# A transposing load in place of PE transposes, for the input of a feed-forward phase

**Profile.** The page is one execution under the profiler, slowest core; times in us unless marked ns, Lnnn a source line. Parts: engine busy times, 40 slices in busy tenths (PEclk is TensorE's granted clock), DMA queues, the critical chain, the costliest instruction groups (busy, mean ns, idle before and its releaser), DMA issues.

```text
span 1741.2 us, 27196 instructions; the slowest of 8 cores (1729.6 to 1741.2 us)
## 1 busy us (share of the span) xinstructions
PE 1575.6 (90%) x9112; PEld 768.5 (44%) x9216; DVE 596.6 (34%) x1413; ACT 571.8 (33%) x1730; POOL 107.9 (6%) x127
## 2 busy tenths in 40 slices
PE   1596795899999996499999999999999999999998
PEld 1243353455555553244444444444444444444443
DVE  2324573567677677311111111121121121121211
ACT  1376483778788775111011011010010110110110
POOL 3101121211111000000000000000000000000000
PEclk9898798999999997799999999999999999999999
DMA  9949999984535523393210400300301201202001
GB/s 185 158 95 119 201 159 175 165 221 135 138 118 140 128 86 98 120 332 141 85 37 1 121 1 13 109 1 25 97 0 47 75 1 55 67 0 73 25 1 49
DMA packets 115558, 165.35 MB, mean 95 GB/s; under 512 B 71648, under 2 KB 71648, under 8 KB 113632
## 3 DMA queue, kind: packets, MB, share of 16 engines
q1 hardware_dynamic: 104288, 136.34, 27.3%
q0 software_dynamic: 11136, 27.27, 12.0%
HBM read 140.51 MB, written 69.21 MB: 120 GB/s over the span
## 4 chain that ended last, share of the span: by engine, by line
PE 57%; DMA 0%; SPq 0%; issue 0%; DVE 0%; DVEq 0%
PE pG L671 19%; PE pU L677 19%; PE pD L690 19%; DMA wgu_s<-d_wgu 0%; SPq L625 0%; DVE yt L722 0%; DVEq L721 0%; SPq L640 0%
## 5 line engine op out<-in xcount | busy, mean ns | idle before, releaser
L702 ACT ACTIVATE sg<-pG 128x512 bf16<-128x512 f32 x192 | 114.7, 598 | 834.6 <-PE pG L671 834.6
L671 PE MATMUL pG<-x2s,wgu_s 128*128 128x512 bf16 x1536 | 364.5, 380 | 14.5 <-DMA wgu_s<-d_wgu 14.5
L677 PE MATMUL pU<-x2s,wgu_s 128*128 128x512 bf16 x1536 | 363.2, 379 | 0.0
L690 PE MATMUL pD<-wd_s,hT 128*128 128x512 bf16 x1504 | 329.8, 379 | 1.7
L714 DVE SCALAR_TENSOR_TENSOR hT<-pU,sg 128x512 bf16<-128x512 f32 x192 | 132.8, 692 | 551.2 <-PE pU L677 551.2
L671 PEld LDWEIGHTS pG<-x2s,wgu_s 128*128 128x128 bf16 x1536 | 150.5, 98 | 196.7 <-issue 16.4
L677 PEld LDWEIGHTS pU<-x2s,wgu_s 128*128 128x128 bf16 x1536 | 150.5, 98 | 181.8 <-issue 1.0
L690 PEld LDWEIGHTS pD<-wd_s,hT 128*128 128x128 bf16 x1536 | 150.3, 98 | 181.2
L433 ACT ACTIVATE A<-pS,nmx 128x128 bf16<-128x128 f32 x512 | 180.3, 379 | 43.7 <-DVE nmx L492 36.8
L296 PE MATMUL pJ<-WvS,xnT 128*128 128x512 bf16 x496 | 127.5, 403 | 45.6 <-ACT Vn L407 35.8
L722 DVE SCALAR_TENSOR_TENSOR yt<-pD,yt 128x512 f32<-128x512 f32 x64 | 44.3, 692 | 287.2 <-PE pD L690 287.2
(11 more groups left out here) (42 smaller groups left out, 853.6 us busy)
## 6 DMA issues: line engine op xcount, KB each, us to landing
xt<-x SPq DMA_DIRECT2D x32, 512.0 KB, 8.5
xr<-x SPq DMA_DIRECT2D x32, 512.0 KB, 5.1
d_x<-xr SPq DMA_DIRECT2D x32, 512.0 KB, 4.7
yt<-d_x SPq DMA_DIRECT2D x32, 512.0 KB, 3.5
y<-yt SPq DMA_DIRECT2D x32, 512.0 KB, 3.7
d_wgu<-wgu POOLq DMA_DIRECT2D x24, 512.0 KB, 12.2
wgu_s<-d_wgu SPq DMA_DIRECT2D x24, 512.0 KB, 17.4
d_V<-Vn SPq DMA_DIRECT2D x64, 128.0 KB, 4.8
```

The lines of the kernel that those rows point to most:

```text
L671: mm = t.matmul(pG[h % 2][:], wgu[:, h, 0, j * 128:(j + 1) * 128], x2[s % 2][:, :, j * 128:(j + 1) * 128], start=(j == 0), stop=(j == 7))
L677: mm = t.matmul(pU[h % 2][:], wgu[:, h, 1, j * 128:(j + 1) * 128], x2[s % 2][:, :, j * 128:(j + 1) * 128], start=(j == 0), stop=(j == 7))
L690: mm = t.matmul(pD[n % 4][:], hT[:, k, tb * 128:(tb + 1) * 128], wds[:, k, half * 512:(half + 1) * 512], start=(k == 0), stop=(k == 23))
L702: a.activation(sg[i % 2][:], pG[i % 2][:], AF.Silu, bias=0.0, scale=DEQ).then_inc(s_silu, 1)
```

**Starting point.**

- time, median of 3 runs: 1743.99 us (1743.45 to 1795.81)
- profiled execution: 1742.74 us, span 1741.2 us on the slowest core
- PE busy: 1575.6 us, 90% of the span
- ScalarE busy: 571.8 us, 33%
- PE transposes into pX: 512 matmuls of 128x128, 219 ns each, between 12.2 and 724 us
- evictions of pX by ScalarE: 32 of kind 1 and 32 of kind 2, 1.01 us each
- first matmul of the feed-forward phase: 739.07 us

**Reference program.**

```python
def attn(x):                       # heads attend to each other within one position
    Q, K, V = ((x @ W.T).reshape(b, s, 16, 64) for W in (Wq, Wk, Wv))
    scores = einsum('bshd,bstd->bsht', Q, K) / 8
    return einsum('bsht,bstd->bshd', softmax(scores), V).reshape(b, s, 1024) @ Wfc.T

def ffn(x):                        # int weights, hidden size 3072
    wg, wu, wd = w_gate / 127, w_up / 127, w_down / 127
    return (silu(x @ wg.T) * (x @ wu.T)) @ wd.T

x = x + attn(layernorm(x))         # this sum is x1
x = x + ffn(layernorm(x))
```

**Modification.** The normalized x1 is stored with its rows as they are, and GpSimd writes it straight into the staging buffer of that store. PE no longer transposes it and ScalarE no longer evicts it, so the tiles of kind 1 have pX and the three xn buffers to themselves. Each stripe of the feed-forward phase is loaded by one transfer of 512x1024 that transposes on its way; the matmuls read the loaded tile with a plain row of 512 columns. The computation is the same.

```diff
--- before.py
+++ after.py
@@ -38,8 +38,7 @@
     d_wgu = nc.dram_tensor("d_wgu", [128, 24, 2, 1024], BF16).ap()
     d_wd = nc.dram_tensor("d_wd", [128, 24, 1024], BF16).ap()
     d_x1 = nc.dram_tensor("d_x1", [S_OWN, DM], F32).ap()
-
-    d_xn2 = nc.dram_tensor("d_xn2", [NT, 128, 1024], BF16).ap()
+    d_xn2 = nc.dram_tensor("d_xn2", [S_OWN, DM], BF16).ap()
 
     d_V = [nc.dram_tensor(f"d_V{i}", [128, 64, 64], BF16).ap() for i in range(2)]
 
@@ -106,12 +105,10 @@
         m = 4 * (s - 1) + 1 + k // 2
         return (2, m) if k and 0 <= m < NT else None
 
-    def ln_tr_at(s, k):
-        if k % 2:
-            m = 4 * (s + 2) + (k - 1) // 2
-            return (1, m) if m < NT else None
-        m = 4 * (s - 1) + k // 2
-        return (2, m) if k and 0 <= m < NT else None
+    def xT_at(s, k):
+
+        m = 4 * (s + 2) + (k - 1) // 2
+        return m if k % 2 and m < NT else None
 
     SLOTS = [(s, k) for s in range(9) for k in range(9) if s < 8 or k <= 6]
     LN_FRONT = 9
@@ -140,7 +137,7 @@
         xt = [sb(f"xt{i}", [128, 1024], F32) for i in range(2)]
         xr = [sb(f"xr{i}", [128, 1024], F32) for i in range(3)]
         xn = [sb(f"xn{i}", [128, 1024]) for i in range(3)]
-        xn2s = [sb(f"xn2s{i}", [128, 8, 128]) for i in range(2)]
+        xn2s = [sb(f"xn2s{i}", [128, 1024]) for i in range(2)]
         Vn = [sb(f"Vn{i}", [128, 1024]) for i in range(2)]
         V2 = [sb(f"V2_{i}", [128, 64, 64]) for i in range(2)]
         A = [sb(f"A{i}", [128, 8, 128]) for i in range(2)]
@@ -217,8 +214,8 @@
                                  xr[m % 3][:]).then_inc(s_x1st[m % 3], 16)
 
                 def store_xn2(m):
-                    sy.wait_ge(s_xTev, ln_no[2, m] + 1)
-                    sy.dma_start(d_xn2[m], xn2s[m % 2][:]).then_inc(s_x2st[m % 2], 16)
+                    sy.wait_ge(s_xn, ln_no[2, m] + 1)
+                    sy.dma_start(d_xn2[m * 128:(m + 1) * 128, :], xn2s[m % 2][:]).then_inc(s_x2st[m % 2], 16)
 
                 def store_v(s, b):
                     sy.wait_ge(s_pjev, 24 * s + 2 * b + 2)
@@ -269,11 +266,11 @@
 
             @blk.tensor
             def _(t):
-                def transposes(n, kind, m):
-                    t.wait_ge(s_xn, n + 1)
-                    t.wait_ge(s_xTev, n)
+                def transposes(m):
+                    t.wait_ge(s_xn, ln_no[1, m] + 1)
+                    t.wait_ge(s_xTev, m)
                     for j in range(8):
-                        mm = t.transpose(pX[:, j, :], xn[n % 3][:, j * 128:(j + 1) * 128],
+                        mm = t.transpose(pX[:, j, :], xn[m % 3][:, j * 128:(j + 1) * 128],
                                          ident[:])
                     mm.then_inc(s_xT, 1)
 
@@ -282,7 +279,7 @@
                     src = xnT[s % 2]
                     if q in (0, 8, 16):
                         t.wait_ge(s_w[q // 8], 32)
-                    t.wait_ge(s_xTev, ln_no[1, 4 * s + 3] + 1)
+                    t.wait_ge(s_xTev, 4 * s + 4)
                     if q >= 2:
                         t.wait_ge(s_pjev, q - 1)
                     for j in range(8):
@@ -342,11 +339,11 @@
 
                 t.wait_ge(s_const, 1)
                 for m in range(4):
-                    transposes(m, 1, m)
+                    transposes(m)
                 for i in range(4):
                     qkv(2 * i)
                     qkv(2 * i + 1)
-                    transposes(4 + i, 1, 4 + i)
+                    transposes(4 + i)
                 for q in range(8, 24):
                     qkv(q)
                 for s, k in SLOTS:
@@ -360,8 +357,8 @@
                         transpose_a(v)
                     for q in chunks[1:2]:
                         qkv(q)
-                    if ln_tr_at(s, k):
-                        transposes(ln_no[ln_tr_at(s, k)], *ln_tr_at(s, k))
+                    if xT_at(s, k) is not None:
+                        transposes(xT_at(s, k))
                     if v is not None:
                         av(v)
                     if f is not None:
@@ -382,20 +379,15 @@
                     a.activation(rs[i][:], lg[i][:], AF.Exp, bias=0.0,
                                  scale=-0.5).then_inc(s_rstd, 1)
 
-                def evict_xT(n, kind, m):
-                    a.wait_ge(s_xT, n + 1)
-                    if kind == 1:
-                        s, tt = m // 4, m % 4
-                        if s >= 2:
-                            a.wait_ge(s_pj, 24 * (s - 1))
-                        a.copy(
-                            xnT[s % 2][:].rearrange("p j (i g) -> p (j i) g", g=64)
-                            [:, :, 16 * tt:16 * tt + 16],
-                            pX[:].rearrange("p j (i w) -> p (j i) w", w=16)).then_inc(s_xTev, 1)
-                    else:
-                        if m >= 2:
-                            a.wait_ge(s_x2st[m % 2], 16 * (m // 2))
-                        a.copy(xn2s[m % 2][:], pX[:]).then_inc(s_xTev, 1)
+                def evict_xT(m):
+                    a.wait_ge(s_xT, m + 1)
+                    s, tt = m // 4, m % 4
+                    if s >= 2:
+                        a.wait_ge(s_pj, 24 * (s - 1))
+                    a.copy(
+                        xnT[s % 2][:].rearrange("p j (i g) -> p (j i) g", g=64)
+                        [:, :, 16 * tt:16 * tt + 16],
+                        pX[:].rearrange("p j (i w) -> p (j i) w", w=16)).then_inc(s_xTev, 1)
 
                 def evict_qkv(q):
                     s, r = q // 24, q % 24
@@ -440,12 +432,12 @@
                 rstd(0)
                 for m in range(4):
                     rstd(m + 1)
-                    evict_xT(m, 1, m)
+                    evict_xT(m)
                 for i in range(4):
                     rstd(5 + i)
                     evict_qkv(2 * i)
                     evict_qkv(2 * i + 1)
-                    evict_xT(4 + i, 1, 4 + i)
+                    evict_xT(4 + i)
                 for q in range(8, 24):
                     evict_qkv(q)
                 for s, k in SLOTS:
@@ -455,8 +447,8 @@
                         exps(u)
                     for q in chunks[0:2]:
                         evict_qkv(q)
-                    if ln_tr_at(s, k):
-                        evict_xT(ln_no[ln_tr_at(s, k)], *ln_tr_at(s, k))
+                    if xT_at(s, k) is not None:
+                        evict_xT(xT_at(s, k))
                     if ln_stats_at(s, k):
                         rstd(ln_no[ln_stats_at(s, k)])
                     for q in chunks[2:3]:
@@ -561,10 +553,13 @@
                     i = n % 4
                     gp.wait_ge(s_rstd, 2 * n + 2)
                     gp.wait_ge(s_stat, n + 1)
-                    if n >= 3:
-                        gp.wait_ge(s_xT, n - 2)
+                    if kind == 1 and m >= 3:
+                        gp.wait_ge(s_xT, m - 2)
+                    if kind == 2 and m >= 2:
+                        gp.wait_ge(s_x2st[m % 2], 16 * (m // 2))
+                    dst = xn[m % 3] if kind == 1 else xn2s[m % 2]
                     src = xt[m % 2] if kind == 1 else xr[m % 3]
-                    gp.tensor_scalar(xn[n % 3][:], src[:], nm[i][:, 0:1], rs[i][:, 0:1],
+                    gp.tensor_scalar(dst[:], src[:], nm[i][:, 0:1], rs[i][:, 0:1],
                                      ALU.add, ALU.mult).then_inc(s_xn, 1)
 
                 gp.iota(io1, [[1, 128]], channel_multiplier=0,
@@ -597,7 +592,7 @@
         wds = e_(nc.sbuf_tensor("wd_s", [128, 24, 1024], BF16))
         hT = e_(nc.sbuf_tensor("hT", [128, 24, 512], BF16))
         sg = [e_(nc.sbuf_tensor(f"sg{i}", [128, 512], BF16)) for i in range(2)]
-        x2 = [e_(nc.sbuf_tensor(f"x2s{i}", [128, 4, 1024], BF16)) for i in range(2)]
+        x2 = [e_(nc.sbuf_tensor(f"x2s{i}", [128, 8, 512], BF16)) for i in range(2)]
         yt = [e_(nc.sbuf_tensor(f"yt{i}", [128, 1024], F32)) for i in range(4)]
         pG = [e_(nc.psum_tensor(f"pG{i}", [128, 512], F32)) for i in range(2)]
         pU = [e_(nc.psum_tensor(f"pU{i}", [128, 512], F32)) for i in range(2)]
@@ -621,9 +616,8 @@
                 def load_x2(s):
                     if s >= 2:
                         sy.wait_ge(s_up, 24 * (s - 1))
-                    for i in range(4):
-                        sy.dma_start(x2[s % 2][:, i], d_xn2[4 * s + i]
-                                     ).then_inc(s_x2[s % 2], 16)
+                    sy.dma_start(x2[s % 2][:], d_xn2[s * 512:(s + 1) * 512, :],
+                                 transpose=True).then_inc(s_x2[s % 2], 16)
 
                 def load_x1(n):
                     if n >= 4:
@@ -660,7 +654,7 @@
             @blk.tensor
             def _(t):
                 for s in range(8):
-                    t.wait_ge(s_x2[s % 2], 64 * (s // 2 + 1))
+                    t.wait_ge(s_x2[s % 2], 16 * (s // 2 + 1))
                     for h in range(24):
                         i = 24 * s + h
                         if s == 0:
@@ -669,13 +663,13 @@
                             t.wait_ge(s_silu, i - 1)
```

(4 more changed lines are left out.)

**Estimate beforehand.** Attention was taken as DMA-bound from 270 to 340 us and PE-bound from 410 to 480 us. Sum: 1744 - 13 + 8 = 1739 us, with 8 chances in 10 for 1726 to 1764 us.

**After the run.** The edit hardly moved the run time (-0.31%).

The changed kernel takes 1740.10 us, median of 20 runs; the kernel before, beside it, 1744.55 us. The ratio is 0.9969, 95% interval 0.9957 to 0.9981: 5.4 us less, where 5 us less was forecast. The medians are of all runs; the ratio and the 5.4 us leave out runs of either kernel in which the cores of a die ran slower at a lower clock. The profiled executions agree: the mean span of the eight cores goes from 1734.4 to 1728.8 us, the slowest from 1741.2 to 1734.8 us.

What follows compares the result with a forecast made beforehand.

Steps and rivals of the forecast that it cites:

- a gain of 13 us: Attention phase: 11 us from PE blocks after the DMA-bound stretch plus some 2 us at the phase's end.
- a loss of 8 us: Start of the feed-forward phase: first matmul about 8 us later, because the first transposing load stands before the weights.
- the stretch that PE fills: Attention phase, 410 to 480 us: PE busy 68.78 of 70 us, so work taken from PE there shortens the time.
- a block costs 0.54 us: PE-full stretch of the attention phase: one block of eight transposes holds PE from 406.41 to 406.95, 0.54 us.
- about 20 of the 32 blocks count: Attention stripes 3 to 7, after the DMA-bound stretch: about 20 blocks on the path, 20 x 0.54 = 11 us.
- the last tile's transposes and eviction leave the end of the phase, 2 us: End of the attention phase: the last tile's PE transposes and ScalarE eviction drop out, some 2 us gained.
- the first transposing load delays the first matmul by 8 us: Feed-forward start: 1 MB transposing load estimated at 13 us, between 5 and 38 us, ahead of the weights; about 8 us.
- Later loads are hidden: Feed-forward phase, from the second stripe on: each transposing load is asked for a whole stripe ahead and is hidden.
- The rival: Feed-forward start: first load at scattered-store rate, 38 us, weights waiting; 33 us added, 13 gained, 1764 us; no separate chance given.

**Why the prediction was right, and where its steps were wrong.**

The time was right, 1739 us forecast and 1740.1 us measured, with a ratio of 0.9969 to the kernel before (0.9957 to 0.9981, 5.4 us). The direction rests on a right mechanism. Both terms of the sum, a gain of 13 us and a loss of 8 us, were too large: measured were 6.6 us where PE is full and 1.1 us at the first load. The errors cancelled, and that the sum came within about 1 us is luck.

**The main cause is PE's time in the stretch where PE is full.** Between the first attention scores of stripe 3 and those of stripe 7 the mean core takes 274.4 us before and 267.8 us after, 6.6 us less, more than the whole gain. With blocks of eight idle transposes put back on PE, and nothing else, it is 274.0 us; with a copy by ScalarE put back in place of its eviction, with PE left free, it is 268.2 us; and the kernel before with seven of every eight transposes left out, all else unchanged, takes 268.8 us there. PE's blocks alone move it, from either side. The forecast told the stretch that PE fills from the one that the transfers set, and that held, but for where the full one ends (below). In whole-kernel times this is seen less sharply: the ratio with all idle blocks back is 0.9983 (0.9968 to 0.9999), not 1.000, and that of the kernel before with one transpose of eight 0.9982 (0.9972 to 0.9993). The interval of the first also overlaps that of the change (0.9957 to 0.9981). The 3 us that it leaves to the kernel before are not found in the trace, and what they are stays open.

**Step: a block costs 0.54 us.** It was 0.44 to 0.45 us. The forecast took the time from the block's start to the next instruction's start, but 0.09 us of this stays when the block goes. From the start of a projection to that of the product into pO behind it, it takes 1.82 us without a block between them and 2.27 us with one; to the start of a block it takes 1.73 us (404.90 to 406.63). Two like slots, one without a block, stood in the trace of the kernel before too, 1.82 and 2.27 us. The Trainium skill, "TensorE: Matmul & The Clock Gate", section "Wait — 56ns, not 53.3ns?", gives 55.6 ns from start to start for matmuls of 128 columns at the full clock; eight of them would be 0.445 us by an estimate from that page of the Trainium skill, and this trace agrees with its 0.45 us.

**Step: about 20 of the 32 blocks count.** 16 did, four in each stripe from 3 to 6: 16 x 0.45 = 7 us, and 6.6 us measured. Nine blocks of idle transposes put back in stripes 0 to 2 left stripe 3's start at 371.0 us (370.1 us after the change, 371.4 us before) and the ratio at 0.9957: PE's time is not on the path there, as the forecast said. Stripe 2 does start 14 us earlier after the change (273.9 against 287.8 us), and the wait for V takes it back before stripe 3. These 14 us are not PE's or ScalarE's freed time, for they stay with all idle transposes back (274.4 us) and with ScalarE's copy back (275.2 us), and are gone in the kernel before with one transpose of eight (288.4 us); which other part of the change makes them was not tested. Seven lie behind the first scores of stripe 7, where no projections are left and PE was busy 12.75 of 19.9 us at the end (core 0), and removing them shortened nothing: from these scores to the last layernorm statistics it took 68.0 us with them (mean of three kernels) and 69.5 us without (five).

**Step: the last tile's transposes and eviction leave the end of the phase, 2 us.** Nothing was gained there. From the last layernorm statistics to the first load of the next phase it takes 9.6 us before and 9.9 us after, though the last store is issued 2.2 us sooner behind those statistics (4.45 us against 6.61 us). The first load is issued 5.5 us after GpSimd ends its last tile, in the kernel before and after alike (713.25 + 1.19 to 719.91, and 708.10 + 1.20 to 714.78); a copy by ScalarE that delayed the store by 1.1 us again did not move it (5.5 us). The last store had by then landed for 0.9 to 1.1 us before the change, and for 3.1 to 3.4 us after it. So the chain through PE, ScalarE and the store ran beside a longer one that, by this constant time, starts at GpSimd. What GpSimd does in these 5.5 us, the trace does not show.

**Step: the first transposing load delays the first matmul by 8 us.** It delayed it by 1.1 us, mean of eight cores: 8.9 us before and 10.0 us after from the first load to the first matmul, and 8.8 us with that one stripe loaded plain. The forecast took 13 us for it from a range whose upper end was the scattered store of V, and let the weights wait until it is done (13 us in place of 5). Neither held. It lands in 6.1 to 8.1 us (the first one of each core, mean 7.1), and the four plain loads before, from the first issue to the last landing, take 5.9 to 7.1 us (mean 6.5). The first matmul still starts with the landing of the weights, 0.1 us after it on every core and 1.8 to 4.1 us after the landing of the load. What the load delays is the issue of the weights on the one queue: 5.0 us after the load's issue instead of 2.0 us. They then land in 4.8 us instead of 6.8 us, so 1.1 us is left. Later loads are hidden, as forecast: no matmul of stripes 1 to 7 waits for one. The rival, 38 us at the rate of the scattered store and 1764 us in all, is refuted by this. The Trainium skill, "Advanced Engine Details and Errata", section "X-Bar Transpose (TRN2)", says that transposing transfers are as fast as regular ones. Here the first transposing load took 7.1 us, mean of eight cores, against 6.5 us for four plain loads of the same bytes, so this trace agrees within 0.5 us, while its issue held the queue longer.

**What to carry to other kernels.**

Price a block that is to leave an engine by two like slots of the trace, one with and one without it, and count it only in the stretches where that engine is full: here 16 of 32 blocks at 0.45 us made the gain. Before a chain at the end of a phase is shortened, find what else the barrier waits for: a constant time behind another engine's last instruction shows that the chain is not the one that ends last. A forecast whose terms err alike can be right in its sum, so each term is worth a check of its own.

**What the runs showed of the hardware that was not expected.**

- A transposing load of 1 MB out of DRAM, 512 rows of 1,024 bf16, landed in 6.1 to 8.1 us at the start of the phase, near the 5.9 to 7.1 us of four plain loads of the same bytes, but its issue occupied the sync engine's queue for 4.0 to 6.0 us (four plain loads: 1.7 to 3.0 us). With eight such loads in place of 32 plain ones the profile of a core counts 28,413 packets more (143,971 against 115,558).
- Of two neighbouring cores (0 and 1, 2 and 3, and so on) the one that reaches the feed-forward phase later, each by its own time, waits longer for its first weights: after the change 11.4 to 12.2 us from the load's issue to the first matmul against 8.0 to 8.8 us, before it 9.4 to 10.2 us against 7.3 to 8.6 us. It was so in all 32 pairs of the eight kernels profiled; why was not tested.
- Where PE work was taken out of a stretch in which PE is not full, a lower clock was often granted. From the last scores to the last statistics, core 0 took 19.9 us at a granted clock of 0.91 with its transposes, and 23.7 us at 0.67 in a run without them. With transposes there the clock was 0.79 to 0.98 in all 24 core profiles; without them 19 of 40 showed 0.67 to 0.74. That the missing work is the cause is likely and not shown: after the change itself six of eight cores stayed at 0.83 or above.
